# The last two tiles of a down projection one behind the other, and the last store in two halves

### What is the reference?

```
def ffn(x):                                  # 256 -> 768 -> 256, integer weights times 1/127
    gate = einsum('bsd,hd->bsh', x, wg)
    up   = einsum('bsd,hd->bsh', x, wu)
    return einsum('bsh,dh->bsd', silu(gate) * up, wd)

x = x + 0.5 * ffn(layernorm(x))              # x: 16 x 512 x 256, float32
x = x + attention(layernorm(x))              # q, k with rope, softmax over 512 tokens
x = x + 0.5 * ffn(layernorm(x))              # the end of this one is what the change touches
return x
```

### Which lines change?

The special order of tiles 2 and 3 of the last stream is taken out: tile 2 now gets all of its 6 chunks, then tile 3 all of its own, as every other tile does. Their store is cut in two: tile 2 is stored by one DMA of 128 KB when its addition is done, tile 3 by another. Each partition then writes 1 KB in place of 2 KB by one DMA. The number of products, their operands and banks stay as they were.

```diff
         STORES = [(b, tiles) for b in range(BATCHES) for tiles in (
-            [(0, TILES)] if b < BATCHES - 1 else [(0, 2), (2, 4)])]
+            [(0, TILES)] if b < BATCHES - 1 else [(0, 2), (2, 3), (3, 4)])]
...
                 def down(stream, t):
-                    if stream == LAST_STREAM and t >= HALF_TILES:
-                        if t == HALF_TILES:
-                            down_pair(stream, t)
-                        return
                     step = ("down", stream, t)
                     if run == 0 and stream == 0 and t == 0:
                         wait(down_ready, 3, 3)
...
                     last.then_inc(out_ready, 1)
-
-                def down_pair(stream, t):
-
-                    for u in (t, t + 1):
-                        bank_free(("down", stream, u))
-                        for h in range(CHUNKS - 1):
-                            down_part(stream, u, h)
-                    for u in (t, t + 1):
-                        down_part(stream, u, CHUNKS - 1).then_inc(out_ready, 1)
```

### What does the profiler show before the change?

The page is one execution under the profiler, slowest core; times in us unless marked ns, Lnnn a source line. Parts: engine busy times, 40 slices in busy tenths (PEclk is TensorE's granted clock), DMA queues, the critical chain, the costliest instruction groups (busy, mean ns, idle before and its releaser), DMA issues.

```text
span 129.9 us, 2222 instructions; the slowest of 8 cores (129.1 to 129.9 us)
## 1 busy us (share of the span) xinstructions
PE 123.2 (95%) x800; PEld 111.4 (86%) x800; DVE 87.0 (67%) x227; ACT 72.5 (56%) x144; POOL 64.6 (50%) x75
## 2 busy tenths in 40 slices
PE   5989999999999999999999899999999999999980
PEld 5869888899888899879989598888989999999970
DVE  0397966657476867899898797977779177444330
ACT  4055999984999155075540837376636713967300
POOL 2222289446899859703627673254166002487500
PEclk9999999999999999999999999999999999999999
DMA  2999880000000000000000000000000002100022
GB/s 69 262 310 276 288 285 7 3 0 3 0 0 5 0 0 0 0 5 0 0 0 0 3 0 0 5 0 0 0 0 0 5 0 96 66 5 0 0 81 81
DMA packets 3033, 6.02 MB, mean 46 GB/s; under 512 B 592, under 2 KB 720, under 8 KB 3024
## 3 DMA queue, kind: packets, MB, share of 16 engines
q1 hardware_dynamic: 3024, 5.90, 14.4%
HBM read 4.85 MB, written 1.05 MB: 45 GB/s over the span
## 4 chain that ended last, share of the span: by engine, by line


## 5 line engine op out<-in xcount | busy, mean ns | idle before, releaser
L447 POOL TENSOR_TENSOR hid_lo<-hid,hid_hi 128x512 fp32r<-128x512 f32 (+1 forms) x28 | 29.2, 1059 | 19.2 <-ACT hid_hi L537 18.3
L668 DVE TENSOR_TENSOR hid<-gated,up_ps 128x512 f32<-128x512 f32 (+1 forms) x30 | 17.4, 580 | 13.0 <-ACT gated L528 6.4
L432 POOL TENSOR_TENSOR rstd<-var_eps,minus_half 128x2 f32<-128x2 f32 x12 | 9.4, 781 | 29.2 <-DVE var_eps L628 29.2
L766 PE MATMUL gate_ps<-xt_hi,gate_up_hi 128*128 128x256 f32 (+1 forms) x64 | 17.1, 348 | 0.3 <-ACT gate_up_hi L487 0.3
L537 ACT ACTIVATE hid_hi<-hid 128x512 fp32r<-128x512 f32 (+1 forms) x30 | 15.8, 544 | 2.0 <-DVE hid L668 1.9
L528 ACT ACTIVATE gated<-gate_ps 128x512 f32<-128x512 f32 (+1 forms) x24 | 11.8, 491 | 9.1 <-PE gate_ps L766 8.5
L766 PE MATMUL gate_ps<-xt_lo,gate_up_hi 128*128 128x256 f32 (+1 forms) x64 | 16.5, 338 | 0.0
L766 PE MATMUL up_ps<-xt_lo,gate_up_hi 128*128 128x256 f32 (+1 forms) x64 | 16.3, 336 | 0.0
L766 PE MATMUL up_ps<-xt_hi,gate_up_hi 128*128 128x256 f32 (+1 forms) x64 | 16.3, 336 | 0.0
L766 PEld LDWEIGHTS gate_ps<-xt_lo,gate_up_hi 128*128 128x128 f32 x64 | 11.0, 189 | 1.5 <-DVE xt_lo L651 0.2
L622 DVE BATCH_NORM_STATS2 bn<-resid 128x6 f32<-128x256 f32 x24 | 9.0, 418 | 4.7 <-DMA resid<-x 4.4
(11 more groups left out here) (145 smaller groups left out, 333.9 us busy)
## 6 DMA issues: line engine op xcount, KB each, us to landing
gate_up_int<-gate_up SPq DMA_DIRECT2D x6, 256.0 KB, 6.8
resid<-x SPq DMA_DIRECT2D x4, 256.0 KB, 5.4
turned_qk<-down SPq DMA_DIRECT2D x1, 768.0 KB, 9.8
cross<-qkv SPq DMA_DIRECT2D x2, 256.0 KB, 10.6
rope_sb<-rope SPq DMA_DIRECT2D x1, 512.0 KB, 10.2
out<-resid SPq DMA_DIRECT2D x1, 512.0 KB, 2.6
out<-resid SPq DMA_DIRECT2D x2, 256.0 KB, 2.3
prob<-qkv SPq DMA_DIRECT2D x1, 256.0 KB, 10.8
```

The costliest lines, as they stand in the source:

```text
L432: nc.gpsimd.tensor_tensor(rstd[:, half], var_eps[:, half], minus_half[:], ALU.pow).then_inc(rstd_ready, 1)
L447: nc.gpsimd.tensor_tensor(hid_tile(hid_lo, m), hid[:, m % 3, tokens], hid_tile(hid_hi, m).bitcast(F32), ALU.subtract).then_inc(hid_lo_read ...
L668: nc.vector.tensor_tensor(hid[:, m % 3, tokens], gated[:, m % 2, tokens], up_ps[m % 2][:, tokens], ALU.mult).then_inc(hid_ready, 1)
L766: product = nc.tensor.matmul(out, lhs_t, rhs, start=(first and n == 0), stop=(last and n == len(terms) - 1))
```

### How fast was the old version?

| what | value |
|---|---|
| median of 3 runs | 131.5 us (131.39 to 131.65) |
| profiled execution, its own time | 131.69 us |
| its span on the slowest core, from the first to the last instruction | 129.9 us |
| spans of the 8 cores | 129.1 to 129.9 us |
| TensorE matmuls busy | 123.2 us, 95% of the span |
| VectorE / ScalarE / GpSimd busy | 87.0 / 72.5 / 64.6 us |
| stores of the last batch | 2 of 256 KB, median 2.3 us from issue to landing |

### Faster or slower?

About level: a run takes 0.26% less time than it did.

| what | before | after |
|---|---|---|
| median | 131.54 us (22 runs) | 131.23 us (22 runs) |
| ratio after to before | | 0.9974, 95% interval 0.9963 to 0.9985 |
| profiled execution, span of the slowest core | 129.9 us | 129.4 us |
| spans of the 8 cores | 129.1 to 129.9 us | 128.5 to 129.4 us |

The kernel became faster by 0.26%, which is 0.34 us by the ratio; the interval goes from 0.20 to 0.49 us.

What follows compares the result with a forecast made beforehand. The end was taken as bound by the last two tiles' products, their additions, then the last store; 0.10 us (addition) plus 0.15 us (smaller store) gave 0.25 us saved, hence 131.25 us, range 130.95 to 131.5 us.

Steps and rivals of the forecast that it cites:

- faster by over 0.2%: Outcome class of the forecast for the whole kernel: time falls by more than 0.2%; chance 0.48.
- within 0.2%: Outcome class of the forecast for the whole kernel: time changes by no more than 0.2%; chance 0.45.
- the sum of 0.25 us: Kernel's end: 0.10 us from the earlier last addition plus 0.15 us from the smaller last store, about 0.2%.
- The size of the last store: Last store, issue to landing: 128 KB in place of 256 KB takes an estimated 2.15 us, 0.15 us less.
- The slope: Store landing time against size: 512 KB took 2.6 us, 256 KB 2.3 us, so 128 KB less saves 0.15 us.
- The last addition: VectorE, last tile: addition starts some 0.04 us after its product, at 126.11 in place of 126.21, 0.10 us saved.
- No new wait: TensorE, sixth chunk of tile 2: wanted at 124.11, last low part written by GpSimd at 123.54, 0.57 us left.
- The extra store: Added 128 KB store: issued near 125.1, issue takes 0.33 us, queue idle long before the last one at about 126.55.
- The danger that the prediction named: Kernel's end: smaller pieces land slower or the added store delays the last, 0.5 us lost, 131.9 us; slower: 0.07.
- Shorter pieces: Last store: if pieces of half the length cost the DMA engines as much as before, its saving is zero.

### Why was the prediction right, and where its sum was not?

**The main cause.** The kernel became about 0.3 us faster (0.34 us by the ratio of the slowest cores) because the last store carries 128 KB in place of 256 KB, and because the other 128 KB had left about 1.4 us earlier, while the TensorE still worked on the last tile. The engines are busy with the last store for 0.38 us in place of 0.70 us, and the last of its bytes is moved 1.40 to 1.45 us after the last addition in place of 1.70 to 1.75 us, on all 8 cores. Neither edit does this alone. The mean span (from the first to the last instruction, averaged over 8 cores and all runs) changed by -0.01 +- 0.07 us with only the store split, and by -0.05 +- 0.06 us with only the order changed, while a kernel with the new order and a last store of 128 KB changed it by -0.30 +- 0.07 us. In the new order the smaller last store is thus worth about 0.25 us (-0.05 to -0.30), and the order by itself at most about 0.1 us.

**The time was right.** 131.25 us were forecast, with 130.95 to 131.5 us as the range; 131.23 us were measured. The ratio of 0.9974 lies on the side of "faster by over 0.2%", which had the largest chance, 0.48, but its interval (0.9963 to 0.9985) reaches into "within 0.2%", and the sum of 0.25 us, 0.19%, lay just inside "within 0.2%".

**The size of the last store was too small a term.** The prediction took 0.15 us for 128 KB less, from the landings of 512 KB (2.6 us) and 256 KB (2.3 us) on one core. With last stores of 128, 256 and 384 KB in the new order, the kernel's mean spans lie 0.29 us apart for each 128 KB, and the engines' busy time 0.31 us. The slope was too flat because it was read from the landings of one core in one execution. On the 8 cores of that same execution the last store of 256 KB took anything from 2.0 to 2.6 us to land, while its bytes were through at the same point on all of them: what varied was the time behind the last byte, from about 0.3 to 0.9 us. The medians over 8 cores, 2.7 and 2.25 us, give 0.22 us for 128 KB; the trace of the kernel with the order changed alone, whose stores are of the same sizes, gives 2.8 and 2.1 us, or 0.35 us. The busy share of the DMA engines in the trace of before held the better number: 0.70 us for 256 KB, half of which is 0.35 us. The Trainium skill, page "DMA: Bandwidth & Descriptors", section "Anatomy of one DMA", sets the moving part of a DMA issued from GpSimd at the bytes over 436 GB/s, an estimate of 0.30 us for 128 KB. The stores here, issued by the sync engine, agree with it in the step from one size to the next, 0.31 us, but the store of 128 KB as a whole kept the engines busy for 0.38 us.

**The last addition was right in the trace and perhaps too large at the end.** It was to start 0.10 us earlier, since the addition of the other tile no longer stands just ahead of it. On all 8 cores the gap from the last product to the last addition went from 0.14 or 0.15 us to 0.03 or 0.04 us. But the kernel with the order changed alone, timed twice, gained only 0.05 +- 0.06 us of mean span. Whether the rest was lost or is noise is not settled. With the store term too small and this one perhaps too large, the two errors may partly cancel: the sum of 0.25 us met 0.30 to 0.34 us. That the forecast time of 131.25 us came within 0.02 us of the measured one is in part luck.

**No new wait came up, as forecast.** In the new order the TensorE wants the sixth chunk of tile 2 earlier, and the prediction expected GpSimd to be done in time. In the trace the last low part was ready at 123.47 and wanted at 124.16: 0.7 us were left.

**The extra store was free, as forecast, but only thanks to the order.** Storing three tiles with one DMA and the last tile with another, without an added store, gave a ratio of 0.997 and a mean span of 129.02 us; the change with its added store has 0.9974 and 129.02 us. The danger that the prediction named, a store still in the way of the last one, is real: with the tiles in the order of before and the stores cut as 384 and 128 KB, the last bytes were moved 0.35 us later, and the kernel took 132.0 us against 131.49 us. In the change the store of tile 2 is issued some 1.4 us ahead of the last, and 128 KB need 0.38 us of the engines, so it is gone in time.

**Shorter pieces cost little.** The prediction allowed that pieces of half the length might cost the engines as much as before, which would have left no gain. They did not. Pieces of 1 KB in place of 2 KB moved at 343 GB/s while the engines were full, against 379 to 389 GB/s. With the same 256 KB stored as two DMAs with pieces of 1 KB in the order of before, the engines were busy for 0.77 to 0.78 us on all 8 cores, against 0.70 us with pieces of 2 KB: an estimate of 0.04 us for each 128 KB, by which the gain is smaller.

### What carries over to other kernels?

At the end of this kernel the bytes of the last store count, and they count at the speed of the DMA engines: make the last store small, and see to it that all others are through when it starts. That asks for an order in which the pieces finish one after the other. Here a gap of 1.4 us between them was enough even behind a store of 384 KB, and one of 0.34 us was not enough behind 128 KB, where the split store gained nothing; what lies between was not run. Take the price from the busy share of the DMA engines in narrow windows of several cores, and not from the landing times of two sizes on one core. The Trainium skill, page "DMA: Bandwidth & Descriptors", section "Bandwidth", advises to batch DMAs to 1 MiB or more. For the last store of this kernel the runs show the opposite: 384 KB were 0.58 us slower than 128 KB.

### What did the runs show of the hardware that was not expected?

- Two issues back to back are not 2 x 0.33 us. With the store split and the order of before, the pair took 0.81 us on core 4, and its second issue 0.43 us, where a single last issue took 0.33 us. The last issue so ended 0.51 us after the last addition in place of 0.36 us.
- Before, the last store of 256 KB on core 1 took 2.3 us from its issue at 126.65 to its landing. Its first bytes moved about 0.8 us after the issue and its last about 1.7 us after it; the landing came 0.6 us later, and 0.3 to 0.9 us later over the 8 cores. The Trainium skill, page "DMA: Bandwidth & Descriptors", section "Anatomy of one DMA", puts most of the fixed part of a DMA issued from GpSimd down to the confirmation of the last byte. Here, on the sync engine's path, it was less than half: 0.6 us behind the bytes against 0.8 us ahead of them.
- Three single executions with the same last store of 256 KB had medians of 3.22, 3.12 and 3.03 us from the last addition to the end, while the last byte was moved 1.70 to 1.75 us after the addition on every core of all three. A difference of 0.1 us between two kernels can't be read from the landings or the end of one trace of each; the moment at which the bytes are through repeats to 0.05 us.
